# Third tile of the last unit: one load of 128 partitions, or one of 96 and four of eight

### What does this kernel compute?

```python
w = jnp.einsum('bf,of->bo', wfts, ft_w) + ft_b        # (1024, 5120) x (4, 5120)
b = jnp.einsum('bf,of->bo', bfts, ft_w) + ft_b
acc = stm * jnp.concatenate([w, b], axis=1) + (1.0 - stm) * jnp.concatenate([b, w], axis=1)
l1_x = jnp.clip(acc, 0.0, 1.0)
l2_x = jnp.clip(jnp.einsum('bi,oi->bo', l1_x, l1_w) + l1_b, 0.0, 1.0)
return jnp.einsum('bi,oi->bo', l2_x, l2_w) + l2_b
```

### What was edited?

Piece 2 is tile 2 of the last unit (80 blocks, 10,240 bytes in each of 128 partitions). Before, it is one load. After, partitions 0 to 95 come in one load, and partitions 96 to 127 in four loads of eight partitions each. All five are issued in its place in the same queue and raise the same semaphore, and VectorE waits for 80 in place of 16. The bytes, the transpose of the tile and everything else stay as they are.

```diff
+LOW_PIECE, LOW_FROM, LOW = 2, 96, 8
...
             for i, (first, blocks, tile) in enumerate(PIECES):
-                sp.dma_start(raw[1][:, tile, first * Q:(first + blocks) * Q],
-                             feats[1][:, tile, HALF_F + first * Q:HALF_F + (first + blocks) * Q]
-                             ).then_inc(tail_loaded[i], 16)
+                to = raw[1][:, tile, first * Q:(first + blocks) * Q]
+                part = feats[1][:, tile, HALF_F + first * Q:HALF_F + (first + blocks) * Q]
+                if i == LOW_PIECE:
+                    sp.dma_start(to[0:LOW_FROM], part[0:LOW_FROM]).then_inc(tail_loaded[i], 16)
+                    for p in range(LOW_FROM, P, LOW):
+                        sp.dma_start(to[p:p + LOW], part[p:p + LOW]).then_inc(tail_loaded[i], 16)
+                else:
+                    sp.dma_start(to, part).then_inc(tail_loaded[i], 16)
...
-                dve.wait_ge(tail_loaded[i], 16)
+                dve.wait_ge(tail_loaded[i], 16 * (1 + (P - LOW_FROM) // LOW) if i == LOW_PIECE else 16)
                 turn(1, *piece).then_inc(tail_turned, 1)
```

### What does the profiler show before the change?

The page is one execution under the profiler, slowest core; times in us unless marked ns, Lnnn a source line. Parts: engine busy times, 40 slices in busy tenths (PEclk is TensorE's granted clock), DMA queues, the critical chain, the costliest instruction groups (busy, mean ns, idle before and its releaser), DMA issues.

```text
span 110.8 us, 1852 instructions
## 1 busy us (share of the span) xinstructions
PE 48.2 (44%) x842; PEld 31.6 (29%) x842; DVE 95.1 (86%) x61; ACT 13.3 (12%) x15; POOL 6.2 (6%) x9
## 2 busy tenths in 40 slices
PE   0097000000199950000079991000089985919960
PEld 0085000000056620000035550000045535909940
DVE  0269999999999968999999999999999999999931
ACT  4269992000000000000000000000000000000000
POOL 8900000000000000000000000000000002010000
PEclk9999999999999997555556999655558999997699
DMA  3999999999999999999999999999999999999200
GB/s 65 384 436 429 425 418 421 425 433 421 429 414 421 431 425 418 425 421 421 429 429 429 405 425 425 433 421 425 421 425 416 407 414 407 405 390 366 78 3 2
DMA packets 6583, 42.15 MB, mean 380 GB/s; under 512 B 784, under 2 KB 1808, under 8 KB 3120
## 3 DMA queue, kind: packets, MB, share of 16 engines
q1 hardware_dynamic: 6528, 41.95, 91.8%
q10 hardware_dynamic: 48, 0.10, 0.3%
HBM read 42.04 MB, written 0.00 MB: 379 GB/s over the span
## 4 chain that ended last, share of the span: by engine, by line
DMA 50%; SPq 17%; PE 17%; DVE 12%; issue 1%
DMA raw<-bfts 50%; SPq L177 16%; PE acc L306 16%; DVE raw L253 11%; SPq L181 1%; PE p_x L323 1%; PE p_x L348 0%; DVE mixed L269 0%; PE p_y L352 0%; DVE y_out L277 0%; DVE x L273 0%; DVE x L275 0%
## 5 line engine op out<-in xcount | busy, mean ns | idle before, releaser
L253 DVE STREAM_TRANSPOSE raw<-raw 128x2560 f32<-128x2560 f32 (+3 forms) x48 | 90.7, 1932 | 5.8 <-DMA raw<-bfts 3.8
L306 PE MATMUL acc<-raw,w_diag 128*32 128x256 f32 (+1 forms) x800 | 42.7, 377 | 53.4 <-DVE raw L253 53.4
L306 PEld LDWEIGHTS acc<-raw,w_diag 128*32 128x32 f32 x800 | 26.8, 123 | 68.8 <-DVE raw L253 32.6
L216 ACT COPY w_diag<-w_cols 32x640 f32<-32x640 f32 x8 | 10.4, 1350 | 1.2 <-DVE w_cols L231 1.1
L219 ACT COPY w_sums<-acc 128x256 f32<-128x256 f32 x1 | 0.4, 373 | 73.7 <-PE acc L306 73.7
L198 POOL TENSOR_TENSOR mixed<-w_sums,mix 128x256 f32<-128x256 f32 x1 | 0.7, 726 | 86.1 <-ACT w_sums L219 86.1
L226 DVE COPY to_all<-small 32x128 f32<-32x128 f32 x1 | 0.7, 749 | 4.9 <-DMA small<-params 4.9
L194 POOL MEMSET w_diag<- 128x5120 f32 x1 | 4.4, 4360 | 0.0
L284 PE MATMUL p_cols<-small,to_all 32*128 32x38 f32 x2 | 0.6, 402 | 5.8 <-DVE to_all L226 5.8
L284 PEld LDWEIGHTS p_cols<-small,to_all 32*128 32x128 f32 x2 | 0.5, 308 | 5.8 <-DMA small<-params 5.8
L297 PE MATMUL acc<-part_row,ftb_all 1*128 1x256 f32 x4 | 2.0, 664 | 0.0
(11 more groups left out here) (29 smaller groups left out, 10.1 us busy)
## 6 DMA issues: line engine op xcount, KB each, us to landing
raw<-wfts SPq DMA_DIRECT2D x16, 1280.0 KB, 20.6
raw<-bfts SPq DMA_DIRECT2D x11, 1280.0 KB, 31.6
raw<-bfts SPq DMA_DIRECT2D x6, 640.0 KB, 24.4
raw<-bfts SPq DMA_DIRECT2D x4, 320.0 KB, 17.2
raw<-bfts SPq DMA_DIRECT2D x8, 160.0 KB, 11.6
small<-params ACTq DMA_DIRECT2D x1, 92.8 KB, 4.2
out<-y_out SPq DMA_DIRECT2D x1, 4.0 KB, 1.4
```

Source lines behind the costliest of these rows:

```text
L216: nc.scalar.copy(diag[:, :, :, s], w_cols[:].rearrange("p b o c -> p c b o")).then_inc(w_ready, 1)
L253: return nc.vector.transpose(part, part)
L306: done = nc.tensor.matmul(acc[side][j * Q:(j + 1) * Q, tile * Q:(tile + tiles) * Q], w_diag[:, half * HALF_B + b].rearrange("p q s o -> p ...
```

### How fast was the old version?

| | before |
|---|---|
| median of 3 runs | 112.84 us |
| the profiled execution's own time | 112.59 us |
| its span, first to last instruction | 110.8 us |
| VectorE busy | 95.1 us (86%) |
| TensorE matmul busy | 48.2 us (44%) |
| DMA traffic of the loads' queue | 41.95 MB, 91.8% of 16 engines' span |
| mean granted TensorE clock | 0.846 |

### What was predicted before the run?

Loads bound the kernel up to 88.35 us, then VectorE and TensorE run without waiting for data. An earlier tile gave 112.84 - 0.23 = 112.6 us, a later one 113.6 us; forecast no change beyond 0.3%, 112.7 us, range 112.4 to 113.6 us.

### Did it help?

Run time went up by 7.0%.

| | before | after |
|---|---|---|
| median | 112.7 us (6 runs, 112.57 to 112.96) | 120.82 us (6 runs, 119.87 to 121.45) |
| the profiled execution's own time | 112.59 us | 120.88 us |
| its span | 110.8 us | 119.1 us |
| VectorE busy | 95.1 us | 95.2 us |
| loads' queue, share of 16 engines' span | 91.8% | 91.2% |

The kernel became 7% slower: the ratio is 1.0704, with a 95% interval from 1.0654 to 1.0754.

The account below looks back on a forecast made before the run.

Parts of the forecast that it names:

- this tile's landing sets the end: Last unit's third tile: landing later moves the end nearly one for one; landing earlier gains at most about 0.23 us.
- four more issues cost nothing: Loads' queue: four extra issues add no time, as the transfer is already queued for 20.61 us.
- a load of eight rows keeps at most eight engines busy: Split tile's small loads: if all four use the same eight engines, those get +0.77 us, the other eight -0.77 us.
- a row takes an engine 0.39 us wherever it goes: Split tile: each 10,240-byte row priced at 0.39 us from the plateau's 424 GB/s, 26.5 GB/s for each of 16 engines.
- The strongest way to the other side: Split tile: a lagging engine is among the eight given more rows; tile lands 0.77 us later, 113.6 us; slower had chance 0.30.
- the load of 96 is as good as any: Split tile's first load: not stated in the prediction, which priced all the tile's rows at 0.39 us an engine.
- roughly a third of the engines lag by about 1 us: End of the loads: DMA share of 0.83 then 0.31 after 102 us read as a third of engines lagging about 1 us.
- the relieved engines finish early and bring the tile forward: Split tile: if laggards are among engines with two fewer rows, the end gains 0.23 us, 112.6 us; faster had chance 0.16.

### Why was the prediction wrong?

The main cause: cutting the tile by partitions made its rows slow, although their number and bytes stayed the same. A row of 10,240 bytes took about 750 ns in the load of 96 partitions and up to 1541 ns in the time of the four loads of eight, where it had taken 389 ns. The tile reached VectorE 8.27 us later, and the kernel went from 112.7 to 120.82 us (ratio 1.0704, 1.0654 to 1.0754). For the loads of eight, some 4 us, the runs show where it happens: where several engines write neighbouring partitions at once. For the load of 96, some 3 us, the same reading fits and is not shown.

**That this tile's landing sets the end: right.** A late tile moves the end one for one. VectorE began it at 96.62 us in place of 88.35 us, 8.27 us later, against 8.12 us in the median; the 17.26 us of transposes behind it did not change.

**That four more issues cost nothing: right.** With the tile cut into five loads of the same sizes by columns, 128 partitions each, the kernel took 113.05 us. Some 0.3 us (ratio 1.0028, 1.0014 to 1.0042) can be laid to the number of loads, their shorter rows and the shared semaphore together.

**That a load of eight rows keeps at most eight engines busy: right.** Each load of 16 engines adds 16 semaphore packets to its queue, and the four loads of eight added 8 each (6528 to 6560 packets with the load of 96 in the place of the one of 128). The Trainium skill, "DMA: Bandwidth & Descriptors", section "Why a DMA increments its semaphore by 16 and not by 1", has a transfer of eight rows on the eight lowest-numbered engines; the count agrees, and which eight they are no run here shows.

**That a row takes an engine 0.39 us wherever it goes: wrong, and this step failed.** The prediction took the rate of the steady middle of the stream, 26.5 GB/s an engine, and priced the change in rows: two more for eight engines, +0.77 us, two fewer for the others. But all rows of that stretch belong to loads of 128 partitions; the trace before had no other large load, so its rate was shown for that shape only. The strongest way to the other side was named as +0.77 us and 113.6 us; the loss was ten times as much, because not the count of rows but their duration changed. With the source rows kept and only the destination of the eight rows spread to every fourth partition, the kernel took 116.84 us; with the destination kept and only the source spread, 121.34 us in its one run. Rows over 1000 ns at the end of the stream numbered 29 after the change, 0 with the destination spread and 26 with the source spread. So 4 us of the loss hang on eight engines writing eight neighbouring partitions. The Trainium skill, "SBUF — State Buffer", section "Door 1: The DMA port swizzle (why `[64,N]` ≈ `[32,N]`)", says why this can be: the DMA side of SBUF has 16 ports, four neighbouring partitions share one, and bandwidth goes with the number of ports that a transfer reaches. By that rule eight neighbours reach two ports, four rows stand in line at each, and four times the 389 ns measured here is an estimate of 1556 ns; the longest row measured was 1541 ns. By the same rule every fourth partition from 96 reaches eight ports, and there the longest row at the end of the stream was 929 ns, no longer than with the load of 96 alone (960 ns). In size the rule fits less well elsewhere: a load of 16 neighbours would also have four rows in line at each port, and with two such loads the longest row was 1200 ns. The port of an engine's write is in no row of these traces; the agreement is in durations alone.

**That the load of 96 is as good as any: wrong, and not even weighed.** With the load of 96 alone, and 32 rows of the tile not loaded at all, the kernel took 115.68 us, 3.0 us more than with the whole tile in one load (ratio 1.025, 1.0206 to 1.0294). In its window of 84 to 88 us the engines were as busy as before (97.0%) and moved 240 GB/s in place of 405. The four loads of eight add the other 5.1 us. The same 32 rows add 2.3 us as two loads of 16 (117.95 us, ratio 1.0455) and 1.2 us by the ratios as one load of 32 (117.09 us, ratio 1.0359): the fewer partitions such a load has, the dearer were its rows. With the destination of the four loads of eight spread they add about 1 us (ratio 1.0335), so that only eight engines work on each of them costs no more than that. The Trainium skill, "DMA: Bandwidth & Descriptors", section "The descriptor swizzle", says that in a transfer of 128 partitions each engine writes a port of its own. The traces agree in this much, that only loads of 128 partitions kept 389 ns.

**That roughly a third of the engines lag by about 1 us: right for the end of the stream, not for this tile.** The prediction read the lag from the last two microseconds of the loads and used it here. The semaphore records of the kernel before show three of 16 engines behind at this tile, 1.5 to 1.7 us after the first one. It did not decide the outcome.

**That the relieved engines finish early and bring the tile forward: wrong.** They did not finish early. The first engine was through with the load of 96, six rows, 4.52 us after the tile before, where the eight rows of the whole tile had taken 3.10 us. And the slowness spread to loads that were not touched. The second tile's last engine was through 3.56 us after the first one, in place of 1.66 us; that engines still at the second tile met the others' load of 96 is the reading that fits. The rows of 5,120 bytes behind the tile took 267 ns on average in place of 200 ns.

What stays open: which rows of a load of 96 each engine takes, and so how its 750 ns come about. The runs with the destination and the source spread touch the loads of eight only; for the load of 96, crowding at the destination is the reading that fits, and it was not separated from the source.

### What carries over to other kernels?

Cut a load by columns and leave the 128 partitions whole: five loads by columns cost 0.3 us here, five by partitions 8 us. A rate read from the steady middle of a stream is shown only for the shape of its loads; before rows are shifted between DMA engines, ask where each engine writes, not only how many rows it has. When the traffic falls while the DMA share stays near 1, look at the duration of single packets: the engines are not short of work, their rows take longer.

### What did the runs show of the hardware that was not expected?

- A load of 96 partitions at 10,240 bytes a row ran at rows of about 750 ns in the changed kernel and about 690 ns with nothing else of the tile behind it, where a load of 128 has 389 ns. Leaving out a quarter of a tile made it land later: the last engine was through 6.92 us after the first engine's second tile, in place of 4.77 us.
- The slowing outlives the loads that cause it and reaches back. In the changed kernel the traffic was at 306 to 143 GB/s for some 12 us, although the five loads carry what takes 3.1 us in the steady middle of the stream.
- The engines are never quite together. In the kernel before the last one is through with the second tile 1.66 us after the first, and still VectorE waits only 0.24 us for that tile and 0.27 us for the next.
